# The first image of a conv-attention kernel: loads, averages, weight peak, splits, powers and channel products rearranged

## What was changed

Everything altered lies in the prologue and in the first step. The load of conv_w no longer waits for the first half image, and the small loads come behind it, on two queues. The group averages are two products with a block matrix, which is loaded, in place of transposes and reductions on VectorE. The weight peak is reduced in two parts, and one product with the peak broadcast brings it to all partitions. ScalarE makes the high parts of padded rows and weights, and loads its table of functions at the start. The layer norm's powers on POOL go by pairs of blocks. The shift is added to the first 64 channels alone; the other 64 follow in group 11 of the first step. The channel products are made by doubling, in ten instructions in place of thirteen. Copies of values, the second half's result of the convolution and the statistics of the second image come later in the order, and the counts of warm products are others.

```diff
-        turned_quads = [tile.bitcast(F16) for tile in (bank[:, :], sums_acc[:, :])]
+        turned_quads = [tile.bitcast(F16) for tile in (bank[:, :], scores[2][:, 0:HALF])]
...
         def _(sp):
             for half in range(2):
                 sp.dma_start(image[:, columns_of(half)], x[0, :, columns_of(half)]).then_inc(half_loaded[half], 16)
-            sp.dma_start(ident[:], identity).then_inc(conv_loaded, 16)
-            sp.wait_ge(half_loaded[0], 16)
+            sp.dma_start(averages, group_mean).then_inc(squares_loaded, 16)
+            sp.dma_start(ident[:], identity).then_inc(squares_loaded, 16)
             sp.dma_start(raw_conv, conv_w).then_inc(conv_loaded, 16)
+            sp.wait_ge(conv_loaded, 16)
+            for tile, source in loads[:FIRST_LOADS]:
+                sp.dma_start(tile[:], source).then_inc(first_loaded, 16)
+            for tile, source in loads[FIRST_LOADS + 1::2]:
+                sp.dma_start(tile if isinstance(tile, bass.AP) else tile[:], source).then_inc(weights_loaded, 16)
             for tile, source in expert_loads:
...
 
-            keep_warm(WARMING)
-            pe.wait_ge(conv_loaded, 16 * CONV_LOADS)
+            keep_warm(WARMING + 2)
+            pe.wait_ge(squares_loaded, 2 * 16)
+            pe.wait_ge(to_average, 1)
+            nc.tensor.matmul(bank[:, 0:1], averages, channel_stats[:, 0:1], start=True, stop=True).then_inc(averaged, 1)
+            keep_warm(3)
+            pe.wait_ge(to_average, 2)
+            nc.tensor.matmul(sums_acc[:, 1:2], averages, spread[:, 1:2], start=True, stop=True).then_inc(averaged, 1)
+            keep_warm(1)
             pe.wait_ge(peaks_ready, 1)
-            nc.tensor.matmul(bank[0:1, 0:128], peak[:, 0:1], ident[:], start=True, stop=True).then_inc(peaks_moved, 1)
-            pe.wait_ge(peaks_ready, 2)
-            nc.tensor.matmul(bank[:, 128:129], ones[0:1, :], peak_on_diagonal[0:1, 0:1], start=True,
+            nc.tensor.matmul(scores[2][:, 0:128], peak[:, 0:1].broadcast_to([128, 128]), ident[:], start=True,
                              stop=True).then_inc(peaks_moved, 1)
...
             def first_image():
 
-                keep_warm(WARMING // 2)
+                keep_warm(WARMING)
                 pe.wait_ge(rows_padded, 1)
...
@@ -711,12 +731,11 @@
                 pe.wait_ge(conv_half_taken, 1)
                 turn_layer0(scores[0][:, 0:HALF], 0).then_inc(tokens_turned, 1)
                 conv_products(sums_acc, 1, 4, 27).then_inc(conv_half_ready, 1)
-                keep_warm(3 * WARMING + 6)
+                keep_warm(2 * WARMING + 4)
                 pe.wait_ge(prepared, 1)
                 pe.wait_ge(wide_ready, 1)
-                turn_wide(turned_quads[0], 0).then_inc(keys_turned, 1)
-                pe.wait_ge(conv_half_taken, 2)
-                turn_wide(turned_quads[1], 1).then_inc(keys_turned, 1)
+                for q in range(2):
+                    turn_wide(turned_quads[q], q).then_inc(keys_turned, 1)
 
...
                         job_behind(group)
 
 
-            pe.wait_ge(weights_loaded, 16 * len(loads))
+            pe.wait_ge(weights_loaded, 16 * (len(loads) - FIRST_LOADS))
             score_group(0, 0, 0)
-
+            pe.wait_ge(keys_placed, 2)
+            score_group(0, 0, 1)
+            pe.wait_ge(conv_half_taken, 2)
             turn_layer0(bank, 1).then_inc(tokens_turned, 1)
-            score_group(0, 0, 1)
-            pe.wait_ge(keys_placed, 2)
-            keep_warm(WARMING, sums_acc[:, :])
             steps(step_program)
...
+            def weight_high(taps):
+
+                nc.scalar.activation(w_conv[:, 0, taps, :].rearrange("p t c -> p (t c)"),
+                                     raw_conv[:, taps.start * C:taps.stop * C], ACT.Copy,
+                                     scale=weight_scale[:, 0:1]).then_inc(weights_high, 1)
+
+            def row_high(first, end):
+
+                act.wait_ge(rows_normalised, 1 if first == 0 else 2)
+                nc.scalar.activation(padded[:, 0, first + 1:end + 1, 1:SIDE + 1],
+                                     layer0[:].rearrange("p (r c) -> p r c", c=SIDE)[:, first:end, :], ACT.Copy,
+                                     scale=DATA_SCALE).then_inc(rows_high, 1)
+
+            act.wait_ge(filled, SMALL_FILLS + 1)
+            nc.scalar.activation(primed[:], minus_half[:, 0:1], ACT.Exp)
+            row_high(0, SIDE // 2 + 2)
+            act.wait_ge(scales_ready, 1)
+            for taps in map(slice, FIRST_TAPS, FIRST_TAPS[1:]):
+                weight_high(taps)
+            row_high(SIDE // 2 + 2, SIDE)
+            for tile, source in loads[FIRST_LOADS::2]:
                 act.dma_start(tile if isinstance(tile, bass.AP) else tile[:], source).then_inc(weights_loaded, 16)
...
-            image_rstd(0)
-            layer_rstd(0, 0, 0)
-            layer_rstd(0, 0, 1)
+            def first_rstd(half, pair):
+
+                blocks = slice(4 * half + 2 * pair, 4 * half + 2 * pair + 2)
+                pool.wait_ge(first_stats_ready, 2 * half + pair + 1)
+                link(nc.gpsimd.tensor_tensor(variance[:, 0, blocks], token_stats[:, 0, blocks, 1], eps[:, blocks], ALU.add))
+                nc.gpsimd.tensor_tensor(rstd[:, 0, blocks], variance[:, 0, blocks], minus_half[:, blocks],
+                                        ALU.pow).then_inc(first_rstd_ready, 1)
+
+            pool.wait_ge(group_stats_ready, 1)
+            nc.gpsimd.tensor_tensor(group_rstd[:, 1:2], group_rstd[:, 0:1], minus_half[:, 0:1],
+                                    ALU.pow).then_inc(group_rstd_ready, 1)
+            for half in range(2):
...
             def first_products(which, blocks):
 
-                cosine_products(1, D, blocks, slice(which * HEADS // 2, (which + 1) * HEADS // 2))
+                heads = slice(which * HEADS // 2, (which + 1) * HEADS // 2)
+                cos, pairs, fours, to = (tile.rearrange("p (a h d) -> p a h d", a=BLOCKS, h=HEADS)[:, blocks, heads, :] for tile in (
+                    scratch[:, 2, :], scratch[:, 1, :], scratch[:, 0, :], product[:].rearrange("p h d -> p (h d)")))
+
+                def times(out, one, other):
+                    return nc.vector.tensor_tensor(out, one, other, ALU.mult)
+
+                nc.vector.tensor_copy(pairs[:, :, :, 0], cos[:, :, :, 0])
+                link(times(pairs[:, :, :, 1:D], cos[:, :, :, 1:D], cos[:, :, :, 0:D - 1]))
+                times(fours[:, :, :, 0], pairs[:, :, :, 2], pairs[:, :, :, 4])
+                times(fours[:, :, :, 1], pairs[:, :, :, 6], cos[:, :, :, 7])
+                nc.vector.tensor_copy(to[:, :, :, 1], pairs[:, :, :, 1])
+                times(to[:, :, :, 2:4], pairs[:, :, :, 2:4], pairs[:, :, :, 0:2])
+                link(times(fours[:, :, :, 4:D], pairs[:, :, :, 4:D], pairs[:, :, :, 2:D - 2]))
+                times(to[:, :, :, 4:6], fours[:, :, :, 4:6], pairs[:, :, :, 0:2])
+                times(to[:, :, :, 6:D], fours[:, :, :, 6:D], to[:, :, :, 2:4])
+                link(times(to[:, :, :, 0], fours[:, :, :, 0], fours[:, :, :, 1]))
...
                 link(nc.vector.scalar_tensor_tensor(low, by_block, SPLIT, high, ALU.mult, ALU.subtract))
-                for q in range(2):
-                    last = nc.vector.tensor_copy(
-                        values[:, blocks_of(half), first + q:first + HEADS // 2:2, q * (D + 1):q * (D + 1) + D],
-                        by_block[:, :, 4 * q:4 * q + 4, :])
-                last.then_inc(values_placed, 1)
+                if which == 1:
+                    first_values(which, half)
...
                 for group in range(GROUPS):
                     if "second" in stages:
+                        if group in MOMENTS_AT:
+                            for part in range(2):
+                                channel_moments(SECOND, part)
+                        if group in ANGLES_AT:
+                            for half in range(2):
+                                last = add_shift(half, 1)
+                            last.then_inc(angle_ready, 2)
+                            dve.wait_ge(angle_ready, 2)
                         second_image(group, made)
...
                 columns = slice(first * SIDE, end * SIDE)
-                link(nc.vector.tensor_scalar(layer0[:, columns], image[:, columns], group_stats[:, 0, 0:1],
-                                             group_rstd[:, 1:2], ALU.subtract, ALU.mult))
+                nc.vector.tensor_scalar(layer0[:, columns], image[:, columns], group_stats[:, 0, 0:1],
+                                        group_rstd[:, 1:2], ALU.subtract, ALU.mult).then_inc(rows_normalised, 1)
 
             def pad_rows(first, end):
 
                 by_row = layer0[:].rearrange("p (r c) -> p r c", c=SIDE)[:, first:end, :]
                 high, low = (padded[:, n, first + 1:end + 1, 1:SIDE + 1] for n in range(2))
-                link(nc.vector.tensor_scalar(high, by_row, DATA_SCALE, None, ALU.mult))
+                dve.wait_ge(rows_high, 1 if first == 0 else 2)
```

(135 more changed lines are left out.)

6 lines of the change are left out of this document (1 added, 5 removed).

## The program it belongs to

```python
x = x + conv3x3(group_norm(x, G=32), L0_conv_weight) + bias      # (32, 128, 32, 32)
t = tokens(x)                                                    # 1024 tokens of 128 channels an image
# attention block on u = layernorm(t), 16 heads of 8 channels
c = cos(heads(u) + rx_theta)
P = cumprod(c, axis=-1)
q = concat([prod(c[..., 1:]), P[..., 1:]])                       # keys, queries and values at once
attn = softmax(q @ q.T / sqrt(8)) @ q
x1 = ln(u + attn @ w_comb.T + b_comb)
x2 = ln(x1 + relu(cos(x1[..., :8]) * cos(ry_theta) @ w1.T + b1) @ w2.T + b2)
t = t + x2
t = t + top2_mixture_of_8_experts(layernorm(t))
```

## Where the time went without the edit

| what | value |
|---|---|
| measured time | 620.47 us |
| the profiled execution's own time, and its span | 620.46 us, 618.7 us |
| busy over the span: PE, ACT, DVE, POOL | 90%, 81%, 70%, 33% |
| conv_w asked for, and landed | 4.21 us, 10.8 us |
| first convolution product | 16.48 us |
| first cosine instruction (L1367) of the first half | 31.01 us |
| end of widen (L1430), first half | 39.55 us |
| first exponential (L1019) | 41.61 us |
| first exponential of group 8 (the 17th) | 58.33 us |

### Its profile

One profiled execution on the slowest core, in us unless ns is written; L12 is line 12 of the kernel. 1 busy time (PEld: TensorE's weight loads), 2 busy tenths in 40 slices (PEclk: granted clock), 3 DMA queues, 4 the chain that ended last, 5 costly groups with the idle time before them and its releaser, 6 DMA issues.

```text
span 618.7 us, 11957 instructions; the slowest of 8 cores (614.4 to 618.7 us)
## 1 busy us (share of the span) xinstructions
PE 558.2 (90%) x4778; PEld 189.8 (31%) x4788; DVE 431.6 (70%) x1124; ACT 502.0 (81%) x576; POOL 203.8 (33%) x254
## 2 busy tenths in 40 slices
PE   4997899799989999999989989999799888888777
PEld 1441232233223333323313322232233222323434
DVE  5586766887964787776657777656635686576886
ACT  0029998989999988999999989999888998686124
POOL 4000001215136024046852231348303223253761
PEclk7899999999999999999999999999999999899889
DMA  7010000003410000141120000411200000000021
GB/s 171 13 34 2 1 2 6 30 1 108 136 69 2 2 2 0 23 146 39 66 38 1 2 1 10 138 61 56 49 1 2 1 1 1 1 2 1 4 31 35
DMA packets 23800, 19.92 MB, mean 32 GB/s; under 512 B 14736, under 2 KB 16344, under 8 KB 23744
## 3 DMA queue, kind: packets, MB, share of 16 engines
q1 hardware_dynamic: 21456, 18.23, 10.5%
q10 hardware_dynamic: 2288, 0.92, 0.7%
HBM read 10.68 MB, written 8.39 MB: 31 GB/s over the span
## 4 chain that ended last, share of the span: by engine, by line
PE 50%; ACT 23%; DVE 21%; POOL 2%; issue 2%; DMA 2%; DVEq 0%; POOLq 0%
ACT probs L1019 23%; PE sums_acc L775 19%; PE scores L754 7%; PE bank L783 6%; PE bank L679 6%; PE bank L788 4%; PE scores L783 2%; PE scores L664 2%; DVE block_stats L1299 2%; DVE hidden L1627 1%; POOL rstd L1057 1%; DMA sums<-in_conv_w 1%; DVE context L1531 1%; PE sums_acc L679 1%; DVE sums L1522 1%
## 5 line engine op out<-in xcount | busy, mean ns | idle before, releaser
L1019 ACT ACTIVATE probs<-scores 128x1024 f32<-128x1024 f32 x512 | 482.8, 1054 | 66.0 <-PE scores L754 63.6
L775 PE MATMUL sums_acc<-probs,values 128*32 128x512 f32 x2048 | 268.3, 606 | 1.9 <-DVE sums L1522 1.6
L754 PE MATMUL scores<-keys_queries 32*128 32x512 f16 x1024 | 101.4, 386 | 24.6 <-ACT probs L1019 22.2
L1055 POOL TENSOR_TENSOR variance<-token_stats,eps 128x4 f32<-128x4 f32 (+1 forms) x35 | 10.5, 301 | 244.0 <-DVE token_stats L1302 243.8
L754 PEld LDWEIGHTS scores<-keys_queries 32*128 32x128 f16 x1024 | 25.8, 91 | 148.8 <-ACT probs L1019 110.8
L775 PEld LDWEIGHTS sums_acc<-probs,values 128*32 128x32 f32 x2048 | 43.5, 108 | 71.4 <-issue 64.4
L1094 POOL TENSOR_TENSOR hidden<-hidden 128x512 f32<-128x512 f32 x24 | 30.9, 1289 | 69.9 <-DVE x L1620 43.4
L679 PE MATMUL bank<-padded,w_conv 128*128 128x512 f16 x189 | 47.2, 392 | 1.5 <-DVE padded L1293 1.5
L1627 DVE TENSOR_TENSOR hidden<-bank,gates_unscaled 128x512 f32<-128x512 f32 x44 | 30.2, 687 | 21.8 <-PE bank L788 21.7
L788 PE MATMUL bank<-w_expert,normed 128*32 128x512 f16 x528 | 37.2, 385 | 5.6 <-DVE hidden L1627 3.3
L1057 POOL TENSOR_TENSOR rstd<-variance,minus_half 128x4 f32<-128x4 f32 (+1 forms) x35 | 34.2, 977 | 2.7
(11 more groups left out here) (282 smaller groups left out, 669.2 us busy)
## 6 DMA issues: line engine op xcount, KB each, us to landing
key_rows<-turned SPq DMA_DIRECT2D x12, 256.0 KB
query_rows<-turned SPq DMA_DIRECT2D x12, 256.0 KB
keys_queries<-key_rows SPq DMA_DIRECT2D x12, 256.0 KB
keys_queries<-query_rows SPq DMA_DIRECT2D x12, 256.0 KB
image<-in_x SPq DMA_DIRECT2D x3, 512.0 KB, 3.6
out_image<-image_out SPq DMA_DIRECT2D x48, 32.0 KB, 2.0
sums<-in_conv_w SPq DMA_DIRECT2D x1, 576.0 KB, 6.6
image<-in_x SPq DMA_DIRECT2D x2, 256.0 KB, 4.1
```

The costliest lines, as they stand in the source:

```text
L754: last = nc.tensor.matmul(scores[pair % 3][:, head % 2 * HALF:(head % 2 + 1) * HALF], keys[rows, quad, 128 * blk:128 * (blk + 1)], queries ...
L775: last = nc.tensor.matmul(sums_acc[STRIP * head:STRIP * (head + 1), :], values[:, blk, 8 * (quad // 2) + 2 * head + quad % 2, :], probs[:, ...
L1019: nc.scalar.activation(probs[:, at % RING, :], scores[at % 3][:, :], ACT.Exp, scale=SCORE_SCALE).then_inc(probs_ready, 1)
```

## Expected

With ScalarE and TensorE alternating behind the first exponential, the prologue's saving comes off the end nearly whole: 4.7 us by the first exponential, 0.2 taken off; 620.5 less 4.5 gives 616.0 us, range 613.8 to 618.0.

## Timing with the edit

The kernel needs nearly the same time, 0.33% less.

The changed kernel takes 618.15 us against 620.47 us before (medians of 19 runs each): the ratio is 0.9967 with a 95% interval of 0.9956 to 0.9977. It is faster by 2.0 us by the ratio, 2.3 us by the medians; 4.5 us were forecast. A few executions of either kernel, in which the cores of one die ran at a lower clock, took up to 685 us, and the ratio leaves them out.

The account below looks back on a forecast made before the run.

Parts of the forecast that it names:

- the load ungated from the first half image would land 2 us sooner: Prologue: conv_w, asked for some 1.7 us earlier and competing with fewer small loads, lands 2 us sooner, near 8.5 us.
- front and convolution would give 3 us: Prologue: convolution begins near 14.3 us instead of 16.5, plus up to 1.5 us from earlier clock; together 3, between 1.6 and 3.7.
- the warm products ahead of the convolution, taken as a help only: Ahead of the convolution: more warm products bring the clock up earlier, worth up to 1.5 us of its 7.20 us.
- the way to the other side: Prologue: half-clock warm products delay the convolution, conv_w lands no earlier, second image's convolution stalls 2 to 3 us; about 621.5 us.
- averages and peak would take about as long as before: Between conv_w's landing and the convolution: about the same time, but VectorE no longer makes high parts; one product, one reduction go.
- layer norm, shift, channel products and copies would save 1.7 us: Behind the convolution: power overlap and half the shift save 0.9 us, ten channel instructions for thirteen 0.5, later copies 0.3.
- only 0.2 us would be lost behind the first exponential: First step: some 2.5 us of VectorE work ahead of the second image's padded rows just fits; 0.2 us taken off.
- ScalarE's wait ahead of the seventeenth exponential would stay at 1.09 us: Ahead of group 8: second half starts about 1.6 us later, its path is 1.7 us shorter; wait stays about 1.09 us.

## Afterwards

### Why the saving came, and why it was half of the forecast

**The cause of the gain.** The prologue ends 4.0 us earlier: the first exponential starts at 36.70 us in place of 40.68 us (means of eight cores). The load of the convolution's weights (conv_w) lands 1.76 us sooner, the convolution's first products run at full clock (0.90 us), and VectorE has less to do between convolution and first exponential (1.75 us). What runs show of this is the part of the 21 small loads, which the change moves behind conv_w. With all of them issued by ScalarE at the start again, and all else as changed, the kernel took 620.46 us, ratio 1.0001 to the kernel before, and the first exponential came 1.5 us later. Part of this is that conv_w lands 0.64 us later beside them. On two cores, those with the longest spans, ScalarE, which now makes the high parts ahead of the convolution, was late with them, since its issues and its table load lasted until 15.55 and 14.57 us; and on two others the warm products ahead of the convolution ran at half clock. The other 2.5 us of the shorter prologue were still there in that run, and were eaten up by losses of the kind told below: 1.5 us between the first exponential and the end, and 0.66 us outside of the spans; and in the profiled execution the slowest core was 3.3 us above the mean of the eight, against 1.7 us in the kernel before. The 1.75 us behind the convolution are read from the trace alone; no run undoes them.

**The forecast that the load ungated from the first half image would land 2 us sooner.** It lands 1.8 us sooner, but in the changed kernel the gate has little to do with it: with the gate back the reduction of the peak began at 8.91 us, without it at 8.65 us, and the time was 618.47 us. There data, not the moment of issue, set the landing: asked for 1.4 us earlier, it landed 0.26 us earlier. The Trainium skill, DMA: Bandwidth & Descriptors, section "Issuing engines are not separate DMA queues", says that DMAs of several engines run on the same 16 DMA engines and interleave; the 0.64 us by which ScalarE's loads delayed conv_w on SP's queue agree with it. Gate and small loads, each undone alone, give 0.90 of the 1.76 us; what they do together, or another load, makes the rest, which no run separates.

**The forecast that front and convolution would give 3 us.** They gave 2.23 us (23.08 to 20.85). The convolution itself gave 0.90 us (7.14 to 6.24), as forecast; its start came 1.33 us earlier (15.94 to 14.61) where 2.2 us were forecast. Two terms were sized wrongly. The first is the warm products ahead of the convolution, taken as a help only. On cores 0, 2, 5 and 7 the convolution started 3.7 to 3.8 us after VectorE began to normalise, on the other four 2.5 us. Core 0 shows why: its clock was 0.51 between 12 and 14 us, and the twelve warm products took 4.04 us, where core 3 at 1.00 needed 2.75 us. They stand ahead of the convolution in TensorE's order, so at half clock they hold it back. This is (3.15 - 2.50) = 0.65 us as a mean, read from the traces; no run leaves them out. It was one part of the way to the other side that the forecast named; the other two parts, no earlier landing and a stall of 2 to 3 us at the second image's convolution, did not come.

The second term is that averages and peak would take about as long as before. From the first reduction of the peak, which starts when conv_w has landed, to the first normalised rows it was 1.26 us and is 2.81 us (11.67 - 10.41 and 11.46 - 8.65). VectorE's copy of the averages now stands behind the first half of that reduction in its order, and the power of the group norm behind the copy, while in the kernel before that power was finished ahead of the landing. So of the 1.76 us only 0.21 are left at the rows. What VectorE gives up to ScalarE makes it good: from the rows to the convolution it was 4.27 us and is 3.15 us. No run puts the averages first. On core 3 the warm products ended at 13.87 us and the convolution began at 14.06 us, so the averages alone would bring little there.

**The forecast that layer norm, shift, channel products and copies would save 1.7 us.** From the convolution taken to the first exponential it was 40.68 - 23.08 = 17.60 us and is 36.70 - 20.85 = 15.85 us: 1.75 us. This term was right, and so were its parts: 0.82 us up to the first cosine (0.9 forecast), 0.66 us in the channel products (0.5), 0.27 us from the copies of values (0.3).

**The forecast that only 0.2 us would be lost behind the first exponential.** This is the step that failed most. Lost were 3.98 - 2.77 = 1.21 us as a mean up to the second save of sums (the end of group 31), and more on the cores that set the end. The forecast looked for the loss at VectorE, where the statistics and half of the shift were moved in ahead of the second image's padded rows; that fitted as calculated (TensorE waited 0.22 to 0.24 us on five cores and not at all on three). The loss was TensorE's clock. The change cuts 42 warm products ahead of the keys' turn to 28 and drops the twelve behind the second group of scores. TensorE now has pauses of 1.36 and 1.20 us around the first exponential, and on core 3 the granted clock is 0.53 from 36 to 43 us and 0.57 from 53 to 57 us; the waits that this makes stand on ScalarE's path. From the first exponential to the second save of sums it took 67.24 us in the kernel before, 66.88 us on the one core that stayed at 1.00, and 67.6 to 69.9 us on the seven others. With 13 warm products put into the pauses the clock stayed at 1.00 on all cores, that stretch fell from 68.45 to 66.78 us, and the kernel took 617.56 us, ratio to the kernel before 0.9944 in place of 0.9967. With 18 such products taken from the kernel before, the clock fell on every core and it took 621.93 us, ratio 1.0022 (1.0008 to 1.0035). The Trainium skill, TensorE: Matmul & The Clock Gate, Part 1, puts it as "the default state is throttled, and activity releases the throttle"; the runs agree, with 1.00 on all cores where warm products fill the pauses, and half clock at times on seven cores where they don't. Why one core was spared with the same pauses stays open.

**The order, a smaller part.** TensorE turns the second half only behind the second group of scores, which waits for the first exponential, and VectorE waits 2.19 us for it. The forecast was that ScalarE's wait ahead of the seventeenth exponential would stay at 1.09 us. The wait grew, to 1.59 us on the core at full clock and 1.74 us on core 3. The distance from the first to the seventeenth exponential stayed about as it was at full clock, 16.37 us against 16.7 us, and was 17.05 us or more on the seven other cores. So at full clock the order lost nothing against the kernel before, but it left a gain undone: with the turn put first the distance was 15.67 us on the two cores at full clock, 0.7 us less, and the kernel took 616.81 us, ratio 0.9935.

**A part that no span shows.** Measured time less longest span is 2.4 to 2.5 us in every run with the changed prologue, and 1.74 to 1.94 us in those of the kernel before, so 0.67 us of the saving are lost outside of the cores' first and last instructions; the forecast has no term for it. In the kernel before, ten idle semaphores left it at 1.75 to 1.89 us and one more loaded input at 1.77 us; in the changed kernel, a table load on ScalarE at 11 us or later in place of 0.74 us left it at 2.40 to 2.50 us. What makes it stays open.

**The sum.** 4.5 us forecast, less 0.8 at the front, less 1.0 behind the first exponential, less 0.67 outside, is 2.0 us, against 0.0033 x 620.5 = 2.0 us measured by the ratio (2.3 us by the medians). The direction was right, the size was not.

### What to carry to other kernels

Warm products are no dead weight to be cut once the work ahead of them is shorter: those that fill pauses next to work on the path kept the clock at 1.00 on all eight cores (617.56 us with them, 618.15 us without), while those that stand ahead of ready work held it back by 1.2 us where the clock was low. When a load is made to land earlier, look at what the engine that waits for it has still to do behind the wait: here a copy queued there took back 1.55 of 1.76 us. Before moving work to an engine, look at what its queue still has to issue at that time. And where the time is that of the slowest of eight cores, look at the clock of all of them: in the kernel before with fewer warm products, two cores that were low at the wrong moment were enough for 1.5 us.

### What was not expected of the hardware

- The same program at the same place ran at 1.00 on one core and at 0.53 on another (36 to 43 us). With fewer warm products in the kernel before, a fall cost nothing where ScalarE was the limit, and 1.4 to 2.2 us where TensorE had just been waited for.
- The issue of one small load on ScalarE took 0.45 us, but 1.25 to 2.68 us on two of eight cores while SP issued the experts' loads; conv_w had landed by then.
- The measured time holds 1.80 or 2.47 us beyond the longest span as a mean, depending on the kernel and little on the run (1.74 to 1.94 us and 2.41 to 2.51 us).
